# Residual sums moved from VectorE to ScalarE and GpSimd in a graph-and-experts layer on one Trainium2 core

### What is the reference?

```python
x = x + gnn(layernorm(x), adj, W1, b1, g1, be1, W2, b2, g2, be2)   # batchnorm over all rows, twice
x = x + ffn(layernorm(x), router_w, w1, w2, w3)

def ffn(x, ...):
    probs = softmax(x @ router_w.T)                  # 8 experts
    topk_probs, topk_idx = top_k(probs, 2)           # two experts per row
    h = silu(x @ w1[e].T) * (x @ w3[e].T)            # 341 hidden values
    out = gates-weighted sum of h @ w2[e].T          # only the two chosen experts count
```

### What was edited?

The residual sum of a group is split in two. ScalarE copies the transposed group out of PSUM into an SBUF buffer `gx` (two halves, laid over the weights' staging buffer `st13`), and POOL adds it to the rows of x. DVE keeps the sums' statistics only. TensorE and ScalarE now run through all 16 groups in one loop, with the first chunk's `ranks`, `root` and `exps` fitted in behind groups 6 and 7; logits have one PSUM bank per chunk. `back_to_rows` has two PSUM buffers in place of three, and ScalarE applies the batchnorm 4 groups ahead in place of 6. POOL adds groups 0 to 9 first, then waits for `routed` of the first chunk, and adds groups 10 to 15 one at a time, each ahead of four sends.

```diff
+        gx = st13[:, :, :].rearrange("p b n -> p (b n)")[:, 0:2 * GC].rearrange("p (b n) -> p b n", b=2)
...
+            def residual(g):
+                gp.wait_ge(gx_ev, g + 1)
+                a = rows[:, g * GT:(g + 1) * GT, 0:C]
+                gp.tensor_tensor(a, a, gx[:, g % 2, :].rearrange("p (t c) -> p t c", c=C), ALU.add).then_inc(x2_ok, 1)
+
+            for g in range(CHUNKS[0] // GT + 4):
+                residual(g)
             for c, nt in enumerate(CHUNKS):
                 gp.wait_ge(routed, c + 1)
                 for t in range(chunk0[c], chunk0[c] + nt):
+                    if c == 0 and t % GT == 0 and t // GT + CHUNKS[0] // GT + 4 < GR:
+                        residual(t // GT + CHUNKS[0] // GT + 4)
                     gp.indirect_dma_start(list1, ..., rows[:, t, :], None)
...
+            def gx_out(g):
+                act.wait_ge(outT_mm, g + 1)
+                if g >= 2:
+                    act.wait_ge(x2_ok, g - 1)
+                S.activation(gx[:, g % 2, :], psT[g % 2], ACT.Copy).then_inc(gx_ev, 1)
...
-            AHEAD = 6
+            AHEAD = 4
+            act.wait_ge(split, 2 * E)
             for g in range(AHEAD):
                 bn_apply(g)
-            for c, t0 in enumerate(chunk0):
-                for g in range(t0 // GT, (t0 + CHUNKS[c]) // GT):
-                    xT_out(g)
-                    if g + AHEAD < GR:
-                        bn_apply(g + AHEAD)
-                root(slice(t0, t0 + CHUNKS[c]))
-                exps(c)
+                if 1 <= g < 3:
+                    gx_out(g - 1)
+            for g in range(GR):
+                xT_out(g)
+                if g + 2 < GR:
+                    gx_out(g + 2)
+                if g + AHEAD < GR:
+                    bn_apply(g + AHEAD)
+                if g == CHUNKS[0] // GT:
+                    root(slice(0, CHUNKS[0]))
+                if g == CHUNKS[0] // GT + 1:
+                    exps(0)
+            root(slice(CHUNKS[0], T))
+            exps(1)
...
-            def residuals(c):
+            def sum_stats(c):
                 g0, g1 = chunk0[c] // GT, (chunk0[c] + CHUNKS[c]) // GT
                 for g in range(g0, g1):
-                    dve.wait_ge(outT_mm, g + 1)
-                    a = rows[:, g * GT:(g + 1) * GT, 0:C]
-                    V.tensor_tensor(a, psT[g % 3].rearrange("p (t c) -> p t c", c=C), a, ALU.add).then_inc(x2_ok, 1)
-                    if g > g0:
-                        row_stats(g - 1)
-                row_stats(g1 - 1).then_inc(stat_ok, 1)
+                    ins = row_stats(g)
+                ins.then_inc(stat_ok, 1)
...
             def back_to_rows(g):
                 pe.wait_ge(bnout, g + 1)
-                if g >= 3:
-                    pe.wait_ge(x2_ok, g - 2)
+                if g >= 2:
+                    pe.wait_ge(gx_ev, g - 1)
...
-            for g in range(3):
+            for g in range(2):
                 back_to_rows(g)
             for c, t0 in enumerate(chunk0):
                 g0, g1 = t0 // GT, (t0 + CHUNKS[c]) // GT
                 for g in range(g0, g1):
                     x_cols(g)
-                    if g > g0:
+                    if g > 0:
                         logits(g - 1)
-                    if g + 3 < GR:
-                        back_to_rows(g + 3)
-                logits(g1 - 1)
-                ranks(c)
+                    if g + 2 < GR:
+                        back_to_rows(g + 2)
+                    if c and g == g0 + 1:
+                        ranks(c - 1)
+                if c == len(CHUNKS) - 1:
+                    logits(g1 - 1)
+                    ranks(c)
```

More of the change, by code:

```diff
@@ L136, in build @@
         psW = ps[:, 7, 0:E]
-        psT = [ps[:, b, :] for b in (2, 0, 1)]
+        psT = [ps[:, b, :] for b in (0, 1)]
         psX = [ps[:, b, :] for b in (3, 4)]
-        psL = ps[:, 5, :]
+        psL = [ps[:, b, :] for b in (5, 2)]
         psR = [6 * 512, 7 * 512 - E * CHUNKS[1]]
@@ L161, in build @@
         out_mm, out_ev = sem("out_mm"), sem("out_ev")
-        bnout, outT_mm, x2_ok = sem("bnout"), sem("outT_mm"), sem("x2_ok")
+        bnout, outT_mm, gx_ev, x2_ok = sem("bnout"), sem("outT_mm"), sem("gx_ev"), sem("x2_ok")
         xT_mm, xT_ev, logit_mm = sem("xT_mm"), sem("xT_ev"), sem("logit_mm")
@@ L603, in route @@
                 dve.wait_ge(logit_mm, (t0 + nt) // GT)
-                lg = psL[:, t0 * E:(t0 + nt) * E].rearrange("p (t e) -> p t e", e=E)
+                lg = psL[c][:, 0:n].rearrange("p (t e) -> p t e", e=E)
                 link(V.tensor_reduce(mx, lg, AX, ALU.max))
@@ L691, in stage_table @@
                 table(step, n0, DUE[s] - n0, runs[0:1, 0, :, t], lane[:, 0, :], s == STAGES - 1)
-            residuals(0)
+            sum_stats(0)
             runs = route(0)
@@ L696, in _ @@
                 stage_table(step, 0, runs, CHUNKS[0])
-            residuals(1)
+            sum_stats(1)
             runs = route(1)
@@ L792, in back_to_rows @@
                 pe.wait_ge(bnout, g + 1)
-                if g >= 3:
-                    pe.wait_ge(x2_ok, g - 2)
+                if g >= 2:
+                    pe.wait_ge(gx_ev, g - 1)
                 for u in range(GT):
-                    ins = nc.tensor.transpose(psT[g % 3][:, u * P:(u + 1) * P],
+                    ins = nc.tensor.transpose(psT[g % 2][:, u * P:(u + 1) * P],
                                               gout[:, g * GC + u * P:g * GC + (u + 1) * P], ident[:, :])
@@ L809, in logits @@
                 pe.wait_ge(xT_ev, g + 1)
+                c = int(g * GT >= CHUNKS[0])
                 for u in range(GT):
-                    ins = mm(psL[:, (g * GT + u) * E:(g * GT + u + 1) * E], xT[:, g % 2, u * P:(u + 1) * P],
+                    t = g * GT + u - chunk0[c]
+                    ins = mm(psL[c][:, t * E:(t + 1) * E], xT[:, g % 2, u * P:(u + 1) * P],
                              rwc[:, :], start=True, stop=True)
```

### Where does the old version spend its time?

How to read it: one execution, slowest core, us unless ns; L and a number is a source line. 1 busy time by engine, 2 the same in 40 slices (tenths; PEclk the granted TensorE clock), 3 DMA queues, 4 the chain that set the end, 5 groups by cost and what they waited for, 6 DMA issues and landing times.

```text
span 518.0 us, 9869 instructions
## 1 busy us (share of the span) xinstructions
PE 433.3 (84%) x2805; PEld 388.1 (75%) x2805; DVE 310.4 (60%) x879; ACT 272.5 (53%) x658; POOL 223.4 (43%) x244
## 2 busy tenths in 40 slices
PE   1879969784598359996999999966999999999994
PEld 1546524383598149995999999965999999999993
DVE  6999848876844767552755555532555555555552
ACT  2669879082223146663666666632454555555551
POOL 2245100000574057777777644450444444444443
PEclk9989979976555669997999999996999999999999
DMA  7744000000111325313555421115532332331000
GB/s 213 212 121 123 22 1 0 0 0 1 32 56 55 77 77 141 91 54 116 158 158 152 128 71 69 52 39 167 167 90 80 94 96 85 89 90 45 27 30 21
DMA packets 38478, 42.71 MB, mean 82 GB/s; under 512 B 6879, under 2 KB 31502, under 8 KB 38432
## 3 DMA queue, kind: packets, MB, share of 16 engines
q1 hardware_dynamic: 30704, 24.92, 18.6%
q0 software_dynamic: 7728, 17.19, 9.7%
HBM read 23.08 MB, written 20.39 MB: 84 GB/s over the span
## 4 chain that ended last, share of the span: by engine, by line
PE 78%; DVE 12%; issue 4%; ACT 2%; DMA 2%; POOL 2%; SPq 0%; POOLq 0%; ACTq 0%; DVEq 0%
PE ps L866 26%; PE ps L881 17%; PE ps L873 8%; PE ps L764 5%; PE ps L779 5%; PE ps L811 4%; PE ps L852 4%; PE ps L796 2%; PE ps L805 2%; PE ps L756 2%; PE ps L785 1%; DVE st L507 1%; DMA list<-big 1%; DMA big<-list 1%; PE ps L822 1%
## 5 line engine op out<-in xcount | busy, mean ns | idle before, releaser
L718 DVE TENSOR_TENSOR big<-ps,big 128x341 f32<-128x341 f32 x142 | 73.0, 514 | 114.3 <-ACT big L416 113.9
L866 PE MATMUL ps<-w13s,zTh 128*128 x568 | 127.8, 348 | 0.0
L881 PE MATMUL ps<-w2s,hTs 114*128 (+1 forms) x852 | 119.1, 276 | 0.2
L416 ACT ACTIVATE big<-ps 128x341 f32<-128x341 f32 x142 | 64.8, 457 | 95.7 <-PE ps L866 94.3
L294 POOL DMA_INDIRECT list<-rows,place x64 | 61.8, 965 | 119.6 <-DVE rows L647 100.7
L307 POOL DMA_INDIRECT out_rows<-big x71 | 69.7, 982 | 95.6 <-DVE big L724 89.0
L881 PEld LDWEIGHTS ps<-w2s,hTs 114*128 114x128 f32 (+1 forms) x852 | 106.8, 192 | 0.6 <-issue 0.6
L866 PEld LDWEIGHTS ps<-w13s,zTh 128*128 128x128 f32 x568 | 90.8, 196 | 0.2
L301 POOL DMA_INDIRECT list<-big x71 | 70.5, 993 | 42.2 <-DVE big L724 28.0
L873 PE MATMUL ps<-ident,big 128*114 128x128 f32 x426 | 70.1, 273 | 0.2
L420 ACT ACTIVATE hTs<-ps 114x384 f32<-114x384 f32 x142 | 68.9, 485 | 1.8 <-PE ps L873 1.8
(11 more groups left out here) (143 smaller groups left out, 468.2 us busy)
## 6 DMA issues: line engine op xcount, KB each, us to landing
big<-list SPq DMA_DIRECT2D x71, 131.0 KB, 2.1
big<-list SPq DMA_DIRECT2D x71, 67.0 KB, 2.1
st<-w_t SPq DMA_DIRECT2D x8, 341.0 KB, 6.5
list<-blank SPq DMA_DIRECT2D x9, 131.0 KB
list<-big POOLq DMA_INDIRECT x71, 2.6
out_rows<-big POOLq DMA_INDIRECT x71, 2.3
list<-rows,place POOLq DMA_INDIRECT x64, 2.3
w2s<-w_t SPq DMA_DIRECT2D x8, 114.0 KB
```

Source lines behind the costliest of these rows:

```text
L416: S.activation(sil[:, g % 2, :], ps13[g % 2][:, 0:HF], ACT.Silu).then_inc(silu_ok, 1)
L718: V.tensor_tensor(hsl[:, g % 2, 0:HF], ps13[g % 2][:, HF:2 * HF], sil[:, g % 2, :], ALU.mult).then_inc(h_ok, 1)
L866: ins = mm(o, z[:, b, :], w13_at(e, part, c0, n), start=st, stop=sp_)
L881: ins = mm(psy[g % 2], hTs[0:k, g % 2, j * P:(j + 1) * P], w2_at(e, j, k), start=(j == 0), stop=(j == 2))
```

### How long did it take before?

| | before |
|---|---|
| median of 3 runs | 519.02 us (518.95 to 519.58) |
| the profiled execution's own time | 519.78 us |
| its span in the profile | 518.0 us |
| PE busy | 433.3 us (84%) |
| DVE busy | 310.4 us (60%) |
| ACT busy | 272.5 us (53%) |
| POOL busy | 223.4 us (43%) |

### Faster or slower?

Slower: a run takes 0.71% more time than it did.

| | before | changed |
|---|---|---|
| median | 518.99 us (517.9 to 519.58) | 522.93 us |
| ratio to before | | 1.0071 (95%: 1.0039 to 1.0102) |
| span of the profiled execution | 518.0 us | 521.8 us |

The change costs 0.7%.

A forecast was written before the change was run, and what follows sets the result against it. The bound was a chain: first chunk's logits, routing, second chunk's sums and logits, routing, POOL's 40 sends. A 2 us loss between routings and a first chunk 10 us later at low clock gave +12: 529 us, 521 to 533.

The forecast's parts named there:

- The sums wait behind the sends, a loss of 2 us in place of a gain of 20: Between the routings: overlap looks like some 20 us saved, but POOL's order makes it about 36.5 us instead of 34.4.
- the end no longer moved by as much as the second routing: End of the stage: whatever moves the start of the second routing was said to move the end by as much.
- The first chunk gets 2 us later with the high clock: First chunk: ScalarE's three passes per group take about 2.0 us against TensorE's 1.7, and logits stand behind group 6: 2 us.
- The low clock is likelier, +12 us, near 530: Granted clock staying at its lower level, held somewhat likelier: groups take 3.3 us, +12 us in all, near 530.
- the other case that was priced, +4 us and 523: Granted clock at its high level, held somewhat less likely: +4 us in all, 523 us.
- gaps between the transposes: First chunk: transposes now come with gaps for ScalarE and POOL, given as a reason for the low clock.
- 24 of them in a row having preceded the rise before: Kernel before, first chunk: 24 transposes in a row were said to precede the clock's rise.
- the 10 us at which the low clock was priced: First chunk at the lower clock: groups take 3.3 us and the chunk ends 10 us later.
- the low case: The granted clock stays at its lower level: +12 us, near 530.
- The sum: The whole stage: +12 us with the low clock or +4 with the high one, predicted as 529 us.
- the high case: The granted clock is at its high level: +4 us, 523 us.

### Why was the prediction right in direction and wrong in size?

The main cause of the measured outcome, 0.7% slower where the change was to save time, is POOL's program order. The change lets TensorE and ScalarE run on through the first routing, but the sums of groups 10 to 15 stand between POOL's sends, behind the wait for that routing, and the last of them behind 20 sends. So the second routing began 36.6 us after the first one's end, where it was 34.4 before. With each of these sums put four sends later the interval grew to 41.6 us; with all sums ahead of the sends it fell to 20.4 us in both runs with that order. In the time it showed where 11 matmuls that nobody reads were put ahead of the stage, so that the granted clock was high at its start: with all sums ahead of the sends the kernel took 517.2 us in place of the changed kernel's 528.1, against 522.0 for the kernel before, all three with those matmuls. On top of the order come two smaller losses, 2.65 us in the first chunk and 1.1 us in its routing.

- *The sums wait behind the sends, a loss of 2 us in place of a gain of 20.* Right: the last sum was said to end 32.5 us after the first routing and ended 32.2 us after it, and the interval was said to grow by 2 and grew by 2.21. A gain of 20 us in the time was never shown: with the sums ahead of the sends the interval fell by 16 us, but then the 64 sends stood in one row behind the sums and set the end, and the kernel was only 4.8 us under the kernel before (517.2 against 522.0). There the end no longer moved by as much as the second routing.
- *The first chunk gets 2 us later with the high clock.* Right in kind, 2.65 us: the logits of a group came 1.9 us apart, where they came 1.7 before, and the last ones stand behind group 6.
- *Not foreseen:* DVE's routing of the first chunk takes 1.1 us longer, because POOL's sums of groups 8 and 9 run beside it and hold up two of its operations, by 0.38 and 0.73 us.
- *The low clock is likelier, +12 us, near 530.* This is the step that failed. The clock rose at about 110 us, after 20 transposes with one gap of 1.2 us and the first logits, and stayed high to the end of the first chunk; the other case that was priced, +4 us and 523, is the one that was measured. The step rested on gaps between the transposes, and on 24 of them in a row having preceded the rise before. That second reading was wrong; the rise came within the 17th to 20th, of which four took 0.70 us, where four took 0.85 ahead of them and 0.44 behind:

```profile
108.11 0.85 PE ps L805 x4
108.96 0.70 PE ps L796 x4
109.66 0.44 PE ps L805 x4
```

And the gaps didn't decide: with the same code for the first chunk, and the same gap of 1.16 us after its first eight transposes, the clock stayed low in the profiled executions with all sums ahead of the sends and with each sum four sends later. There the first chunk took 25.0 us in place of 17.4, 10.2 more than before, so the 10 us at which the low clock was priced were right. What was wrong is the choice of the likelier case for this kernel, and the runs show no rule by which it could have been made. One of its four executions, 531.8 us at a mean clock of 0.882, lies near the low case, but has no trace.
- *The sum.* The parts make 2.65 + 1.13 + 2.21 = 6.0 us, and with the extra matmuls ahead of the stage the change cost 6.1. So the +4 of the high case left out the routing's 1.13 and put the other two some 0.9 too low. That the measured 522.9 us meets its 523 is luck: the spans of the plain kernels differ by 3.8, because the unchanged part ahead of the stage ended 1.7 us earlier in the changed kernel's profiled execution, by the moment at which the clock rose.

DVE adding the first chunk from PSUM again, with the rest as changed, took 523.6 us: the first chunk came back by 1.8 us, the interval between the routings stayed at 36.6.

What stays open is the clock itself: with all sums ahead of the sends and no extra matmuls, single executions lay between 505.2 and 523.8 us, those of the kernel before on the same chip between 504.3 and 519.4, and the runs don't show what decides its level in one.

### What carries over to other kernels?

Before work is moved to a free engine, read what stands before it in that engine's program: POOL was idle enough, but a wait for the first routing and 20 sends of 1.26 us stood ahead of the last sum, so the overlap won on TensorE and ScalarE was lost in the queue. Sums that others wait for belong ahead of sends that nobody waits for yet, and the gain ends where the sends, moved back, set the end themselves. And price TensorE's two clock levels as two cases where a stage starts after an idle stretch: here the same code took 17.4 or 25.0 us.

### What did the runs show of the hardware?

**TensorE can be busy without a gap and keep the low clock.** In the kernel before, the second chunk, after 8.8 us without work, ran 31 us at 1.2 GHz (a granted clock of 0.50 in every stretch from 135 to 170 us). Windows (stretch, its length, busy us and instructions of PE, PEld, DVE, ACT, POOL, then granted clock, DMA share, GB/s):

```profile
110.00:113.00 3.00, 3.00 (x30) 3.00 (x30) 2.89 (x11) 2.63 (x5) 0.00 (x0) 1.00 0.00 0
...
140.00:150.00 10.00, 10.00 (x50) 10.00 (x50) 4.41 (x15) 3.26 (x6) 7.58 (x8) 0.50 0.17 56
```

The mix of transposes and eight-column logits is the same in both chunks; at the high clock (1.00, 2.4 GHz) TensorE did 30 matmuls in 3 us, at the low one 50 in 10 us. TensorE's busy share in these rows is partly modelled.

**A sum on POOL holds up an addition on DVE.** In the changed kernel's timeline:

```profile
123.38 1.18 POOL L296 TENSOR_TENSOR rows<-rows,st 128x512 f32<-128x512 f32 x1 [0.98 <-ACT st L395]
123.69 1.09 DVE L633 TENSOR_TENSOR arena<-arena,sm 128x192 f32<-128x192 f32 x1
```

The same DVE operation took 0.36 us before. Here it ends at 124.78, 0.2 us after POOL's sum; another (L630) took 0.74 in place of 0.36, ending 0.2 us after the sum before. Reductions with one operand beside the same sums kept their 0.62 us. The Trainium skill, page "SBUF — State Buffer", section "Who interferes with whom", says that a DVE instruction with two SBUF inputs contends with a GpSimd instruction that reads SBUF, and that one with at most one SBUF input does not, unless it runs in a mode that uses both of DVE's ports. These rows agree, with 1.09 against 0.36 us for the one and 0.62 for the reductions. A single input is no safeguard in itself, though: a TENSOR_SCALAR on 1x8 integers (L682), begun 0.02 us after a sum, took 1.18 us, where the same operation took 0.16 in the kernel before (L661). In which mode it ran, no run shows.
